# The high one-hots of the count build, made four steps at a time in a layout that TensorE reads with a stride of eight

### What does this kernel compute?

```python
def sage_conv(x, edge_index, Wl, bl, Wr):
    src, dst = (edge_index[0], edge_index[1])
    msg = x[src]
    agg = jax.ops.segment_sum(msg, dst, num_segments=N_NODES)
    cnt = jax.ops.segment_sum(jnp.ones((edge_index.shape[1],), x.dtype), dst, num_segments=N_NODES)
    agg = agg / jnp.maximum(cnt, 1.0)[:, None]
    return agg @ Wl.T + bl + x @ Wr.T
...
h = jax.nn.relu(sage_conv(x, edge_index, W1l, b1l, W1r))
out = sage_conv(h, edge_index, W2l, b2l, W2r)
```

### Which lines change?

The high one-hots of four steps are made by one `tensor_tensor` comparison of 128x3200 elements, with step and half of the step innermost as in the low ones, against a counter that holds each number eight times. The ring becomes four blocks of four steps for both; TensorE's moving operand is then read with a stride of eight fp16 elements. The two repeated counters lie in the memory of the first layer's weights, so these weights are now loaded by ScalarE's queue after the build, at tile 12 of the first pass. The counter copies and three small memsets come earlier in VectorE's order.

```diff
-HOTS = LOWS_AT_ONCE * (LOW_BLOCKS - 1)
+HOTS = LOWS_AT_ONCE * LOW_BLOCKS
...
-        for s, n in enumerate(("w1l", "w1r")):
-            load_weights(w_a4[:, s, :, :], a[n].rearrange("(k p) n -> p k n", p=P))
-        for s, n in enumerate(("w2l", "w2r")):
-            load_weights(w_b[:, :, s * DIM:(s + 1) * DIM], a[n].rearrange("(k p) n -> p k n", p=P))
+        s_dense = pr.sem("dense_layers_loaded")
+
+        def load_dense_layers():
+            built = s_step_hot, BUILD_STEPS
+            for s, n in enumerate(("w1l", "w1r")):
+                pr.dma("act", s_dense, w_a4[:, s, :, :], a[n].rearrange("(k p) n -> p k n", p=P), built)
+            for s, n in enumerate(("w2l", "w2r")):
+                loaded = pr.dma("act", s_dense, w_b[:, :, s * DIM:(s + 1) * DIM], a[n].rearrange("(k p) n -> p k n", p=P))
+            return loaded
...
+        LOWS = 2 * LOWS_AT_ONCE
+        low_counter = w_a[:, :].bitcast(F16)[:, 0:P * LOWS].rearrange("p (n s) -> p n s", s=LOWS)
+        hot_counter = w_b[:, :, :].rearrange("p k n -> p (k n)").bitcast(F16)[:, 0:WIDE * LOWS].rearrange("p (n s) -> p n s", s=LOWS)
+        V(lambda e: e.tensor_copy(low_counter, counter[:, 0:P].unsqueeze(2).broadcast_to([P, P, LOWS])), pr.last("dve"))
+        V(lambda e: e.tensor_copy(hot_counter, counter[:, 0:WIDE].unsqueeze(2).broadcast_to([P, WIDE, LOWS])))
...
-            V(lambda e, q=q: e.scalar_tensor_tensor(out=steps_key[:, q, 0:BUILD_STEPS], in0=moved, scalar=float(WIDE),
+            V(lambda e, q=q: e.scalar_tensor_tensor(out=hot_key[:, q, :], in0=moved, scalar=float(WIDE),
                                                     in1=by_steps(4 + 2 * q), op0=ALU.mult, op1=ALU.add), t)
...
-        hot_ring = in_ring[:, 0:HOTS * 2 * WIDE].rearrange("p (s q n) -> p s q n", s=HOTS, q=2)
-        low_counter = in_ring[:, HOTS * 2 * WIDE:][:, 0:P * LOWS].rearrange("p (n s) -> p n s", s=LOWS)
+        hot_ring = in_ring[:, 0:LOW_BLOCKS * WIDE * LOWS].rearrange("p (m n s) -> p m n s", m=LOW_BLOCKS, s=LOWS)
...
         def build_dve(e):
-            for s in range(BUILD_STEPS):
+            for s in range(0, BUILD_STEPS, LOWS_AT_ONCE):
+                block, steps = s // LOWS_AT_ONCE % LOW_BLOCKS, min(LOWS_AT_ONCE, BUILD_STEPS - s)
                 if s >= HOTS:
-                    e.wait_ge(s_built, s - HOTS + 1)
-                if s % LOWS_AT_ONCE == 0:
-                    n = 2 * min(LOWS_AT_ONCE, BUILD_STEPS - s)
-                    e.tensor_tensor(low_ring[:, s // LOWS_AT_ONCE % LOW_BLOCKS, :, 0:n], low_counter[:, :, 0:n],
-                                    low_keys[:, 2 * s:2 * s + n].unsqueeze(1).broadcast_to([P, P, n]), ALU.is_equal)
-                for q in range(2):
-                    made = e.tensor_scalar(hot_ring[:, s % HOTS, q, :], counter[:, 0:WIDE], steps_key[:, q, s:s + 1], None, ALU.is_equal)
-                made.then_inc(s_step_hot, 1)
+                    e.wait_ge(s_built, s - HOTS + LOWS_AT_ONCE)
+                for to, count, keys in ((low_ring, low_counter, low_keys), (hot_ring, hot_counter, hot_keys)):
+                    wide = count.shape[1]
+                    made = e.tensor_tensor(to[:, block, :, 0:2 * steps], count[:, :, 0:2 * steps],
+                                           keys[:, 2 * s:2 * (s + steps)].unsqueeze(1).broadcast_to([P, wide, 2 * steps]), ALU.is_equal)
+                made.then_inc(s_step_hot, steps)
...
                 for q in range(2):
-                    m = e.matmul(banks[:, bass.ds(bank_at, WIDE)], low_ring[:, s // LOWS_AT_ONCE % LOW_BLOCKS, :, 2 * (s % LOWS_AT_ONCE) + q], hot_ring[:, s % HOTS, q, :],
+                    block, of = s // LOWS_AT_ONCE % LOW_BLOCKS, 2 * (s % LOWS_AT_ONCE) + q
+                    m = e.matmul(banks[:, bass.ds(bank_at, WIDE)], low_ring[:, block, :, of], hot_ring[:, block, :, of],
                                  start=False, stop=False, skip_group_check=True)
...
             if n == LATE_AT:
+                l_dense = load_dense_layers()
                 late_prep()
```

More of the change, by code:

```diff
@@ L378, in residual_gnn @@
         V(lambda e: e.memset(ones_16[:, :], 1.0))
+        V(lambda e: e.memset(zeros_b[:, :], 0.0))
+        V(lambda e: e.memset(eps[:, :], LN_EPS))
+        c_one = V(lambda e: e.memset(ones[:, :], 1.0))
+        LOWS = 2 * LOWS_AT_ONCE
[3 more added lines that the diff above has]
+        V(lambda e: e.tensor_copy(hot_counter, counter[:, 0:WIDE].unsqueeze(2).broadcast_to([P, WIDE, LOWS])))
         window_no, pair_no, window_top = part_of[:, 0:2], part_of[:, 2:4], part_of[:, 4:6]
@@ L404, in residual_gnn @@
         low_key = low_keys.rearrange("p (s q) -> p q s", q=2)
+        hot_keys = steps_key.rearrange("p q s -> p (q s)").bitcast(F16)[:, 0:2 * BUILD_STEPS]
+        hot_key = hot_keys.rearrange("p (s q) -> p q s", q=2)
         below_top = pre[:, COLS + 3 * EDGE_TILES + 3 * DIM + S4:][:, 0:2 * PAIRS].rearrange("p (b j) -> p b j", b=2)
@@ L519, in residual_gnn @@
                 for b in (2, 0, 1)]
-        LOWS = 2 * LOWS_AT_ONCE
         in_ring = xT[:, :, :].rearrange("p k n -> p (k n)").bitcast(F16)
-        hot_ring = in_ring[:, 0:HOTS * 2 * WIDE].rearrange("p (s q n) -> p s q n", s=HOTS, q=2)
-        low_counter = in_ring[:, HOTS * 2 * WIDE:][:, 0:P * LOWS].rearrange("p (n s) -> p n s", s=LOWS)
+        hot_ring = in_ring[:, 0:LOW_BLOCKS * WIDE * LOWS].rearrange("p (m n s) -> p m n s", m=LOW_BLOCKS, s=LOWS)
         low_ring = pair_rows[:, :].bitcast(F16).rearrange("p (m n s) -> p m n s", m=LOW_BLOCKS, s=LOWS)
-        V(lambda e: e.tensor_copy(low_counter, counter[:, 0:P].unsqueeze(2).broadcast_to([P, P, LOWS])))
         count_tile = lambda j: t_count[j * P:(j + 1) * P, :].rearrange("p (k n) -> p k n", n=P)
@@ L596, in build_sp @@
                 e.dma_start(count_tile(j), slot[j % RING]).then_inc(s_tile_out[j % RING], 16)
-        V(lambda e: e.memset(zeros_b[:, :], 0.0))
-        V(lambda e: e.memset(eps[:, :], LN_EPS))
-        c_one = V(lambda e: e.memset(ones[:, :], 1.0))
         members = work[3][0:PAIR_ROWS, 0:2 * P].rearrange("p (b r) -> p b r", b=2)
@@ L1187, in to_hidden @@
                     m = T(lambda e, q=q, l=l, r=r, ps=ps, wdt=wdt: e.matmul(ps[:, 0:wdt], l, r, start=(q == 0), stop=(q == 3)),
-                          freed if q == 0 else None, scaled[c], xt_ready if q == 0 else None, l_w)
+                          freed if q == 0 else None, scaled[c], xt_ready if q == 0 else None, l_w, l_dense)
                 reader[i] = made[c] = A(lambda e, ps=ps, c=c, mt=mt, wdt=wdt: e.activation(
```

### Where does the old version spend its time?

One profiled execution on the slowest core, in us unless ns is written; L12 is line 12 of the kernel. 1 busy time (PEld: TensorE's weight loads), 2 busy tenths in 40 slices (PEclk: granted clock), 3 DMA queues, 4 the chain that ended last, 5 costly groups with the idle time before them and its releaser, 6 DMA issues. The chain is left out here.

```text
span 3037.6 us, 32378 instructions
## 1 busy us (share of the span) xinstructions
PE 2471.0 (81%) x9483; PEld 1629.1 (54%) x9484; DVE 1394.4 (46%) x3940; ACT 708.7 (23%) x1552; POOL 932.0 (31%) x927
## 2 busy tenths in 40 slices
PE   4777988996884999999999999999947787547680
PEld 2444977434763555565556555677723344435560
DVE  7998755455673001030101001455636555636568
ACT  3777644112442000010001000354400000103112
POOL 0000256665664300000000000012267665566640
PEclk8898998997996999999999999999978989769885
DMA  6656677343332544444444444333287888536541
GB/s 234 246 238 253 198 233 217 126 144 120 111 105 71 167 153 129 156 132 148 135 150 131 149 124 140 103 98 103 77 213 252 266 269 261 188 111 198 179 134 42
DMA packets 209534, 493.89 MB, mean 163 GB/s; under 512 B 46457, under 2 KB 128430, under 8 KB 209134
## 3 DMA queue, kind: packets, MB, share of 16 engines
q1 hardware_dynamic: 134353, 297.50, 30.6%
q10 hardware_dynamic: 39005, 137.07, 13.3%
q0 software_dynamic: 36032, 57.60, 7.1%
HBM read 374.71 MB, written 117.32 MB: 162 GB/s over the span
## 5 line engine op out<-in xcount | busy, mean ns | idle before, releaser
L792 POOL DMA_INDIRECT table_dense_weights<-pair_weight,dst x416 | 408.5, 982 | 607.8 <-DVE weights_c L845 350.6
L1522 PE MATMUL banks<-own_term,features_and_rows 128*128 128x391 f32 (+1 forms) x1656 | 552.3, 491 | 0.0
L2105 POOL DMA_INDIRECT features_and_rows<-table_heads,src x376 | 399.6, 1063 | 223.4 <-issue 105.8
L1522 PEld LDWEIGHTS banks<-own_term,features_and_rows 128*128 128x128 f32 x1656 | 312.2, 189 | 226.8
L1548 DVE TENSOR_SCALAR features_and_rows<-banks,hop_bias 128x391 f32<-128x391 f32 (+1 forms) x24 | 15.0, 624 | 780.2 <-PE banks L1522 780.2
L947 PE MATMUL banks<-split_rows,count_columns 128*128 128x512 f32 x1200 | 320.5, 415 | 17.5 <-issue 9.3
L2506 PE MATMUL banks<-features_and_rows,edge_to_window 128*128 x880 | 232.3, 426 | 107.9 <-DVE edge_to_window L2467 60.0
L1522 PE MATMUL banks<-features_and_rows 128*128 128x391 f32 (+1 forms) x840 | 282.4, 491 | 0.0
L947 PEld LDWEIGHTS banks<-split_rows,count_columns 128*128 128x128 f32 x1200 | 228.6, 194 | 70.9 <-issue 15.6
L2506 PEld LDWEIGHTS banks<-features_and_rows,edge_to_window 128*128 128x128 f32 x880 | 180.2, 209 | 159.9 <-issue 126.2
L558 PE MATMUL banks<-features_and_rows,pair_and_bias_rows 128*128 128x400 f16 x806 | 185.3, 395 | 85.4 <-DVE features_and_rows L540 41.3
(11 more groups left out here) (425 smaller groups left out, 2985.8 us busy)
## 6 DMA issues: line engine op xcount, KB each, us to landing
hidden<-table_counts SPq DMA_DIRECT2D x305, 160.0 KB
table_dense_weights<-weights_c ACTq DMA_DIRECT2D x26, 1600.0 KB, 5.7
own_term<-table_dense_weights SPq DMA_DIRECT2D x52, 782.0 KB
features_and_rows<-table_rows_by_edge SPq DMA_DIRECT2D x58, 528.0 KB
pair_and_bias_rows<-table_edge_rows ACTq DMA_DIRECT2D x52, 512.0 KB
weights_c<-table_edge_rows ACTq DMA_DIRECT2D x52, 512.0 KB
own_term<-table_dense_weights SPq DMA_DIRECT2D x34, 780.5 KB
table_rows_by_edge<-features_and_rows SPq DMA_DIRECT2D x48, 528.0 KB
```

Source lines behind the costliest of these rows:

```text
L792: e.indirect_dma_start(out=self.table, out_offset=bass.IndirectOffsetOnAxis(ap=self.place[:, t:t + 1], axis=0), in_=self.values[:, t:t + 1 ...
L1522: m = e.matmul(psum[b][:, 0:wide], z_block(block)[:, f * P:(f + 1) * P], streamed[tile % STREAM][:, lo - from_column:lo - from_column + wi ...
L2105: e.indirect_dma_start(out=to[:, k, :], out_offset=None, in_=t_h, in_offset=bass.IndirectOffsetOnAxis(ap=src[:, t:t + 1], axis=0)).then_in ...
```

### What were the times without the change?

| what | us |
|---|---|
| median of 3 runs (lowest to highest) | 3041.39 (3030.63 to 3042.83) |
| the profiled execution, its own time | 3039.42 |
| its span in the trace | 3037.6 |
| busy over the span: PE, DVE, ACT, POOL | 2471.0, 1394.4, 708.7, 932.0 |
| the build's high one-hots on DVE (L540, 806 of them): first start, last start | 36.6, 295.1 |
| L540 busy, L537 busy (DVE) | 196.9, 68.7 |
| L558 busy (PE matmuls, 806 of them) | 185.3 |
| L576 and L579 busy (ACT copies, 196 and 192 of them) | 95.7, 95.5 |

### What was expected?

VectorE was taken to bound the count build; 12 us saved over 101 blocks, less 1.3 us at the start and 0.9 at the end, plus about 0.9 given back, made about 11 us: 3030 us, range 3012 to 3110.

### Faster or slower?

New time over old: 1.1022, so slower.

The changed kernel takes 3343.36 us (median of 4 runs, 3340.31 to 3350.72) where the kernel before took 3036.28 beside it (4 runs, 3030.63 to 3042.83): a ratio of 1.1022, 95% interval 1.0995 to 1.1048. It is 307 us slower.

What follows compares the result with a forecast made beforehand.

Steps and rivals of the forecast that it cites:

- The step that failed: In the build, TensorE's strided moving operand was taken to cost up to 62 ns a matmul before it shows.
- the free case: In the build, TensorE's strided reads stay within its room and add nothing to the time; kernel 3030 us.
- dearer case: In the build, strided reads make a matmul 407 ns, 806 of them 328 us; kernel about 3120 us; slower had 0.38.
- The room of 62 ns: TensorE's slack in the build: a matmul takes 232 ns where the new block allows 294.
- VectorE's saving: In the build, a VectorE block of four steps falls from 2.47 to 2.35 us, 12 us over 101 blocks.
- the saving would shorten the build: VectorE bounds the build, so its 12 us saved shorten it until TensorE becomes the slower.
- the small terms: Build's ends: TensorE's first step 1.3 us later, three steps left at the end (0.9 us), earlier copy and memsets return 0.9.
- The later weight loads: First layer's weight loads move to a stage that does not need them for many tiles, costing nothing.

### Why was the prediction wrong?

The change made VectorE build the high one-hots of four steps in one comparison, at the price that TensorE reads its moving operand with a stride of eight fp16 elements. It was forecast at 3030 us (3012 to 3110), about 11 us faster than before, and took 3343.36 against 3036.28, a ratio of 1.1022 (1.0995 to 1.1048).

**The main cause.** A matmul whose 400 moving columns lie 16 bytes apart takes 711 ns instead of 232. 806 of them are 573 us, and the build, which was 255.8 us long with TensorE idle for 70.8 of them, became 571.9 us long and TensorE's throughout (50.00 of 50 us busy). Varying the stride alone shows it: in the changed kernel with the high one-hots laid out at a stride of four a matmul took 362 ns and the kernel 3089.62 us, and at a stride of two 224 ns and 3045.43 us, a ratio of 0.9993 (0.9961 to 1.0024) to the kernel before. Strides of six and ten took 533 and 717 ns. The price goes by the number of 16-byte pieces that the columns touch, 1.8 ns each, and it shows once that exceeds the time of the columns themselves.

The Trainium skill, on its page "Advanced Engine Details and Errata", section "SBUF Cachelines", says that SBUF has 16-byte cachelines and that at least two hits on a line are needed to absorb its latency. The ceiling from eight elements on agrees with the 16 bytes. On the two hits the measurement differs and decides: a stride of four has two fp16 columns on each line and still took 362 ns instead of 232.

**The step that failed** is the one that left the stride's cost for TensorE out of the sum: "The stride of the moving operand may thus cost up to 62 ns a matmul before it shows." The cost was 711 - 232 = 479 ns. The prediction had said that its rows could not decide between this case and a dearer one, and gave a slower kernel a chance of 0.38; it still took the free case for its time, and the 3120 us of its own dearer case lay above its range. The room of 62 ns was not there either. It was worked out from 232 ns, the mean within a run of matmuls, and left out what stands between the runs: with the loads of control numbers described below, 16 steps (32 matmuls) took TensorE 9.93 us in the kernel before, 310 ns a matmul, where the new block was to allow 294.

**The prediction's dearer case, that the stride slows TensorE's reads enough to lose time, was the right mechanism with the wrong size.** Its price was taken from the weight loads, which were read with a stride of eight already: 152 ns against 96 for packed ones, 56 ns over 128 columns, or 0.44 ns a column; for 400 columns that gave 407 ns a matmul and 3120 us. The matmuls show (711 - 232) / 400 = 1.20 ns a column. The two operands do not pay alike: at strides of six, eight and ten the weight loads took 130, 147 and 141 ns, while the matmuls went from 533 to 711 and 717. So a weight load's price says that a stride costs something, and not what it costs a moving operand. The 56 ns were not quite like for like either: the 152 ns are a mean over both levels of TensorE's clock, 144 ns at 2.4 GHz and 166 at 1.2 (medians), and the packed loads ran at 2.4. Why the loads pay less is open.

**VectorE's saving was sized rightly.** A block of four steps was forecast to fall from 2.47 to 2.35 us, from the low one-hots' rate; it took 2.33 in the changed kernel and 2.34 with a stride of two.

**That the saving would shorten the build by about as much was wrong too.** The reason given was that VectorE was busy 50.00 of 50 us and that TensorE, with 37.26, had room. With a stride of two VectorE's blocks saved 13 us and the build only 2.7, and VectorE's wait for TensorE grew from 9.4 to 16.3 us. TensorE's idle time was not room, and VectorE did not hold the build in most of it: only for 44 of the 403 steps did TensorE's matmul begin within 0.25 us of the end of VectorE's high one-hot, and with a stride of two for none. TensorE's own queue makes 26 loads of control numbers of 1.7 to 6.0 us, median 3.0, one in 16 steps, and they cover 59.8 of the 70.8 us that TensorE stands inside the build of the kernel before, and 52.3 of 63.1 with a stride of two. With them 16 steps take TensorE 9.9 us in both kernels, where VectorE needs 9.9 before and 9.4 after. That the loads hold TensorE is read from the traces; a run without them was not made, and with a stride of eight, where TensorE is busy throughout, the same loads leave it no idle time.

**Of the small terms** one came out the other way: TensorE's first step was put 1.3 us later and came 0.8 earlier (40.6 against 41.4 us), since in both kernels TensorE's last wait before it is, by the profile, for ScalarE's zeroing of the banks (14.6 and 13.7 us) and not for VectorE.

**The later weight loads, put at nothing, cost little if anything:** between the start of the first pass's long run of products and the first dense product, the kernel with a stride of two took 203.9 us (319.2 to 523.1) and the one before 200.2 (323.4 to 523.6); the changed kernel and its other strides took 201.3 to 209.0. The loads are the only thing that the change moved there, but they were not put back alone.

### What carries over to other kernels?

Before an operand's layout is turned for the sake of the engine that writes it, price the engine that reads it: count the 16-byte pieces that the moving columns touch and take 1.8 ns for each, against the time of the columns. Against the 232 ns of packed columns, two fp16 elements apart cost nothing that showed in the kernel's time (12 ns a matmul at 2.4 GHz, none at 1.2), four cost half as much again, eight tripled the matmul. And an engine that is busy all of a window bounds it only as long as the next engine's period, with its register loads and waits counted in, is clearly shorter.

### What did the hardware show that was not expected?

The price of a strided column does not depend on TensorE's clock. With a stride of four both levels occur in one build, and the weight loads, one to a matmul, follow each other by 0.36 us at a granted clock of 0.50 (1.2 GHz) and at 1.00 (2.4 GHz):

```profile
66.90:70.10 3.20, 3.20 (x10) 1.30 (x10) 1.43 (x3) 0.99 (x2) 0.00 (x0) 0.50 0.51 210
69.25 0.15 PEld L579 LDWEIGHTS banks<-features_and_rows,pair_and_bias_rows 128*128 128x128 f16 x1 [0.22 <-issue]
69.61 0.14 PEld L579 LDWEIGHTS banks<-features_and_rows,pair_and_bias_rows 128*128 128x128 f16 x1 [0.21 <-issue]
...
71.00:74.00 3.00, 3.00 (x10) 1.24 (x9) 2.55 (x3) 2.10 (x5) 0.00 (x0) 1.00 0.00 0
72.13 0.14 PEld L579 LDWEIGHTS banks<-features_and_rows,pair_and_bias_rows 128*128 128x128 f16 x1 [0.22 <-issue]
72.49 0.14 PEld L579 LDWEIGHTS banks<-features_and_rows,pair_and_bias_rows 128*128 128x128 f16 x1 [0.21 <-issue]
```

Packed columns do depend on it: 170 ns a matmul at 1.00 and 333 at 0.50 in the kernel before.

The build of the changed kernel ran at 0.50 as well, as far as two signs tell, although its windows print 1.00: its trace has no record of the clock before 628 us, and the view counts such time as full speed. The first sign is TensorE's own times. Its first transposes behind the build (L1022; busy us, mean ns) took 421 ns in the changed kernel, before that first record; with a stride of ten they took 422 ns while the clock was recorded at 0.50 and 272 ns once it was at 1.00:

```profile
L1022 PE MATMUL banks<-identity,x_nodes 128*128 128x128 f32 x18 | 5.3, 421 | 0.0
...
L1022 PE MATMUL banks<-identity,x_nodes 128*128 128x128 f32 x11 | 3.2, 422 | 0.0
L1022 PE MATMUL banks<-identity,x_nodes 128*128 128x128 f32 x34 | 6.5, 272 | 0.0
```

The second is that the other three executions of the changed kernel show a mean clock of 0.841 over the whole, as the one with a stride of ten does (0.841), where the profiled one shows 0.933. So strides of six, eight and ten ran their builds at 1.2 GHz with TensorE busy in all of a 50 us window, and a stride of four ran at 2.4 GHz from about 100 us to its build's end, busy in all of one too; all agree on 1.78 to 1.81 ns a piece. Why the clock rose in one and not in the others was not looked into. A build that waits on these reads loses nothing by the lower clock.

VectorE kept its rate in every layout: the comparison of 3200 fp16 elements took 1.82 us with eight, four or two elements innermost.
